# A graph network's layers on one core: the first round of each layer with VectorE's operands in accumulator banks, and edge weights spread by TensorE

## The chip, the cores and the metric

One NeuronCore of one Trainium2 chip. The metric is device time in microseconds (us) of one execution, from the first to the last instruction of the core with what lies around them. The kernel before took 9455.91 us, the median of 3 runs (9445.86 to 9458.88).

## The reference

A graph of 50,000 nodes with 128 features and 25,000 edges, sorted by destination. Four blocks follow each other, each ending in x = layernorm(x + block(x)): a graph convolution, a residual propagation network of five layers, a normalised convolution with edge features, and an attention block. The change lies in the second block. Its input has one cluster only (all nodes have the segment 0), so the node state that enters is one row for all. Cut to what matters:

```
def prop(z):                       # weighted sum over the edges
    return segment_sum(edge_weight[:, None] * z[src], dst)
for i in range(5):                 # layers
    z = h @ W[i] + b[i]
    x_start = prop(z)
    xi = h
    for _ in range(5):             # rounds
        xi = (prop(xi) + x_start) / 2.9
    out = gamma[i] * (xi - mean(xi)) / sqrt(var(xi) + 1e-5) + beta[i]
    h = where(out > 0, out, 0.01 * out)
```

## The kernel before, in words

**Edges as positions.** The 25,000 edges are cut into T = 200 tiles of 125 edges, each tile on 128 positions. Nodes that receive no edge all share one state, so the propagation works on a table of 200 x 128 positions in DRAM (`tabs`, three of them used in turn) and not on the nodes. The table `gidx` in SBUF holds, for each position, the row that its edge reads.

**Layers and rounds.** The first layer (l = 0) is worked out by scalars and doesn't take part here. Layers 1 to 4 each have NL = 5 rounds (k = 0 to 4), and each round has 50 groups of GR = 4 tiles, so 200 gathers. All engines run the same loops, each its own instruction stream, with semaphores between them (`l_ft`: transposes done, `l_sc`: scan done, `l_z`: node products done, `l_za`: their sum stored, `l_ev`: rows ready, `l_tab`: rows stored). Several of these semaphores start with a credit of 2, which is how an engine may run two groups ahead; most buffers have two halves, chosen by q % 2. The helper `lagged` makes TensorE and VectorE do the first part of group n + 1 before the second part of group n.

**One group of the first round (k = 0).**
- GpSimd (`l1_gather`, line 1018) issues one indirect DMA per tile: 128 rows of 512 bytes from the table into a ring G of 20 tiles. Every second group it first waits until TensorE has used the ring's older tiles. In the first round of a layer it also works out one power for the layer's coefficients after four gathers.
- TensorE (`forward`, lines 1368 and 1375) turns the four tiles (features on partitions) into a bank FT, and multiplies the group's own node rows HTR with the layer's weights into a bank ZB.
- ScalarE (`turned_act`, lines 1327 and 1331) applies the layer's scale and shift to the stored node rows (into HTR, that is HT or OT) and to the turned rows (into M). All of this is in SBUF but for the bank that it reads.
- VectorE (`scanned`, `leaky_nodes`, `rows_out`): leaky step on M (line 1408), leaky step on the next group's HTR (line 1400), product of M with the edge weights WR (line 1413), the running sum over the edges, restarted at each destination by the bytes in `keyrow` (the scan, line 1421, into UT or UO in turn), the bias added to ZB and stored in `big` (line 1426), and for the group before this one the sum of the bank BK with `big` into Y (line 1443).
- TensorE (`backward`, lines 1384 and 1386) makes BK from the scan's result: a product of a small table with the bias (512 columns) and four products with weights plus identity.
- SP (`l1_stores`, `l1_loads`) stores Y into the next table (line 995) and loads the weights of the group five groups ahead: 512 weights, spread by the DMA itself to all 128 partitions (line 985, 256 KB), and a short row table (line 986).

The next round's gathers wait until all stores of a round have landed.

**Inner rounds (k = 1 to 4).** The weights are in the matrix that TensorE multiplies the gathered rows with (line 1365), so the scan reads the bank FT directly; VectorE does only the scan and line 1443 (in k = 4 other steps, lines 1431 and 1434, for mean and variance).

**Before the layers**, a setup block sorts out keys and coefficients on VectorE, while ScalarE's queue fills a table of 25.6 MB with zeros and SP's queue stores the prepared rows (line 229), the weights among them, and waits for them at the block's end (line 232).

Of the kernel before, what the change touches and what calls it, by code (L numbers as in the profile page):

```python
# [7 lines left out]
P, D = 128, 128  # L8
N, E = 50000, 25000
TE = 125  # L10
T = E // TE
# [24 lines left out]
def build(nc, x0, src, dst, ea, ew, w0, b0, w1, b1, gamma, beta, w2, b2, we, be, coef, linw, linb, asrc, adst, out):  # L36
# [28 lines left out]
    def dram(name, shape, dt=F32):  # L65
        return nc.dram_tensor(name, shape, dt).ap()

    with ctx:
# [4 lines left out]
        w_d = dram("w_d", (T * P,))  # L73
# [64 lines left out]
        tcol = sb("tcol", [P, 1])  # L138
        mcol = sb("mcol", [P, 1])
# [54 lines left out]
        ZB = big[:, 8192:8192 + NJ * D]  # L194
        KEEP, VA, VB = [tview(k) for k in range(10, 13)]
# [7 lines left out]
        with nc.Block() as block:  # L203
            @block.sync
            def _(sp):
                sp.wait_ge(s_ms, 3)
                n = 0
                for g in range(2):
                    lo = g * TG * TE
                    for t_, v in ((DI, dst), (SI, src), (WF, ew)):  # L210
                        sp.dma_start(t_[:, g, 1:TE + 1],
                                     v[lo:lo + TG * TE].rearrange("(t e) -> t e", e=TE)).then_inc(s_ld, 16)
                        n += 1
                prev = dst[0:E].rearrange("(t e) -> t e", e=TE)
                with nc.allow_non_contiguous_dma(reason="one edge of each tile"):

                    sp.dma_start(DI[1:TG, 0, 0:1], prev[0:TG - 1, TE - 1:TE]).then_inc(s_ld, 16)
                    sp.dma_start(DI[:, 1, 0:1], prev[TG - 1:T - 1, TE - 1:TE]).then_inc(s_ld, 16)
                    sp.dma_start(DI[:, 0, TE + 1:TE + 2], prev[1:TG + 1, 0:1]).then_inc(s_ld, 16)
                    sp.dma_start(DI[0:TG - 1, 1, TE + 1:TE + 2], prev[TG + 1:T, 0:1]).then_inc(s_ld, 16)  # L220
                sp.wait_ge(s_ky, 1)
                sp.dma_start(keys_d.rearrange("(g t) i -> t g i", g=2), RT).then_inc(s_tp, 16)
                sp.wait_ge(s_tp, 16)
                flat = keys_d.rearrange("t i -> (t i)")
                sp.dma_start(keyrow[:, 0:T * P], flat.partition_broadcast(P)).then_inc(s_tp, 16)
                sp.dma_start(keyrow[:, T * P:TP * P], flat[0:U * P].partition_broadcast(P)).then_inc(s_tp, 16)
                sp.wait_ge(s_cf, 1)
                for row, v in ((coef_d[0, :], FA), (q_d, FB), (w_d, VB)):
                    sp.dma_start(row.rearrange("(g t i) -> t g i", g=2, i=P), v).then_inc(s_cs, 16)
                sp.dma_start(keep_d.rearrange("(g t) i -> t g i", g=2), KP8).then_inc(s_cs, 16)  # L230
                sp.wait_ge(s_tp, 48)
                sp.wait_ge(s_cs, 64)
# [17 lines left out]
            def _(dve):  # L250
# [51 lines left out]
                for again in range(2):  # L302
# [20 lines left out]
                    link(dve, "dve", nc.vector.tensor_copy(cin2.rearrange("p k g -> p (k g)"), PS[0:TG, 7, 0, 0:4]))  # L323
                nc.vector.memset(mv[:, 0, 0, 1:2], 0.0).then_inc(s_cf, 1)
# [575 lines left out]
        def positions(pool):  # L900
# [16 lines left out]
        FT_, BK_, ZB_ = (0, 1), (2, 3), (4, 5)  # L917
# [3 lines left out]
        l_w, l_wr, l_base, l_m, l_rows, l_keep, l_pad, l_first = (  # L921
            sem("l_" + n) for n in "w wr base m rows keep pad first".split())
# [57 lines left out]

        def l1_loads(sp, i, q):
            n = NB * i + q
            tile = n * GR
            c = q % NG
            sp.dma_start(WR[:, c, :], w_d[bass.ds(tile * P, GR * P)].partition_broadcast(P)).then_inc(l_wc[c], 16)
            sp.dma_start(QR[0:GR, c, :], q_d.rearrange("(t f) -> t f", f=P)[bass.ds(tile, GR), :]).then_inc(l_wc[c], 16)
# [334 lines left out]
        def turned_act(act, l):  # L1321

            for i, q in every_group(act):
                h, n, g = q % 2, (l - 1) * GPR + NB * i + q, group_no(l, 0, i, q)
                steady(act, n + 1, g + 3, g + 1)
                act.wait_ge(l_z, n + 1)
                nc.scalar.activation(HTR[h][:].rearrange("p s f -> p (s f)"), zt_at((NB * i + q) * GR), ACT.Identity,
                                     bias=tcol[:, 0:1], scale=scol[:, 0:1]).then_inc(l_hc, 1)
                act.wait_ge(l_ft, g + 3)
                act.wait_ge(l_sc, g + 1)  # L1330
                nc.scalar.activation(M[:, GR * h:GR * h + GR, :], PS[:, FT_[h], :, :], ACT.Identity,  # L1331
                                     bias=tcol[:, 0:1], scale=scol[:, 0:1]).then_inc(l_he, 1)
# [21 lines left out]
        def l1_pe(pe, l, k):  # L1354

            def forward(i, q):
# [13 lines left out]
                if k == 0:  # L1370
                    m = (l - 1) * GPR + n
                    pe.wait_ge(l_hl, m + 1)
                    pe.wait_ge(l_za, m + 1)
                    for j in range(GR):
                        ins = nc.tensor.matmul(PS[:, ZB_[h], j, :], HTR[h][:, j, :], wmat[:], start=True, stop=True)
                    ins.then_inc(l_z, 1)

            def backward(i, q):
# [3 lines left out]
                if k == 0:  # L1382
                    pe.wait_ge(l_wc[q % NG], 32 * (NB // NG * NI * (l - 1) + NB // NG * i + q // NG + 1))
# [10 lines left out]
        def l1_dve(dve, l, k):  # L1394
            last = k == NL - 1

            def leaky_nodes(i, q):
                u, n = HTR[q % 2][:].rearrange("p s f -> p (s f)"), (l - 1) * GPR + NB * i + q
                dve.wait_ge(l_hc, n + 1)
                nc.vector.scalar_tensor_tensor(u, u, 0.01, u, ALU.mult, ALU.max).then_inc(l_hl, 1)  # L1400

            def scanned(i, q):
# [3 lines left out]
                if k == 0:  # L1406
                    dve.wait_ge(l_he, n + 1)
                    nc.vector.scalar_tensor_tensor(half, half, 0.01, half, ALU.mult, ALU.max).then_inc(l_lr, 1)
# [3 lines left out]
                    dve.wait_ge(l_wc[q % NG], 32 * (NB // NG * NI * (l - 1) + NB // NG * i + q // NG + 1))  # L1412
                    nc.vector.tensor_tensor(half, half, WR[:, q % NG, :], ALU.mult).then_inc(l_mu, 1)
# [5 lines left out]
                if last:  # L1419
                    dve.wait_ge(l_zc, n + 1)  # L1420
                nc.vector.tensor_tensor_scan(S[h], keyrow[:, bass.ds(tile * P, GR * P)],  # L1421
                                             half if k == 0 else bank(FT_[h]), S[1 - h][:, GR * P - 1:GR * P],
                                             ALU.mult, ALU.add).then_inc(l_sc, 1)
                if k == 0:
                    dve.wait_ge(l_z, n + 3)
                    nc.vector.tensor_tensor(zt_at(tile).rearrange("p (s f) -> p s f", f=D), PS[:, ZB_[h], :, :],
                                            wide(bias, P, GR), ALU.add).then_inc(l_za, 1)
# [36 lines left out]
        NCOEF = 6  # L1464
# [7 lines left out]
        def coefficients(dve, l):  # L1472
# [14 lines left out]
            dve.wait_ge(l_col, v + 6)  # L1487

# [7 lines left out]
        with nc.Block() as block:  # L1496
# [44 lines left out]
            def _(dve):  # L1541
                dve.wait_ge(s_gb, 32)

                def layer(l):
# [24 lines left out]
                    else:  # L1569
# [3 lines left out]
                                                ident[:, 0:GR].unsqueeze(2).to_broadcast([P, GR, D]), ALU.mult)  # L1573
                        nc.vector.tensor_tensor(wplus[:], wmat[:], ident[:], ALU.add).then_inc(l_wr, 1)
                        for k in range(NL):
                            l1_dve(dve, l, k)
# [28 lines left out]
            def _(pe):  # L1605
                def layer(l):
# [9 lines left out]
                    pe.wait_ge(l_wr, l)  # L1616
                    for k in range(NL):
                        l1_pe(pe, l, k)
# [809 lines left out]
```

## Time and profile before

| | |
|---|---|
| median of 3 runs | 9455.91 us |
| the profiled execution, its own time | 9455.72 us |
| its span, first to last instruction | 9453.9 us |
| busy: GpSimd, TensorE, VectorE, ScalarE | 71, 61, 52, 26 per cent |
| first rounds of the four layers | 301.7, 301.4, 300.6, 299.9 us |
| second rounds of the four layers | 261.1, 261.5, 260.1, 260.2 us |

Busy shares are averages over stages with different limits, so they say little of one round; the rounds are read one by one, each from its first gather to the next round's first gather. In the profile PE is TensorE, PEld its weight loads, DVE VectorE, ACT ScalarE, POOL GpSimd and SP the engine that only issues DMAs. A row of the timeline has the start and the duration in us, engine, line, operation, what it writes and reads, how many instructions were merged into it, and in brackets how long the engine had been idle and what ended that.

### The profile page before, as it was taken

How to read it: one execution, taken by the hardware profiler on the slowest of the kernel's cores; microseconds unless marked ns; L12 is line 12 of the kernel's file. 1: busy time of each engine (PE TensorE's matmuls, PEld its weight loads, DVE VectorE, ACT ScalarE, POOL GpSimd, SP SyncE). 2: the span in 40 equal slices, each digit the busy share in tenths (PEclk: the TensorE clock that was granted, in tenths of full speed). 3: DMA queues.
4: the chain of work that ended last, by engine and by line, in shares of the span. 5: the costliest groups of instructions: out<-in, count | busy, mean ns of one | idle time of the engine just before them, and what ended most of it. 6: DMA issues, size and time to landing. Idle time of an engine off the chain costs nothing. (4 is left out here: it accounts for less than half of the span.)

```text
span 9453.9 us, 109668 instructions
## 1 busy us (share of the span) xinstructions
PE 5807.2 (61%) x24229; PEld 4281.7 (45%) x24229; DVE 4952.6 (52%) x12073; ACT 2449.6 (26%) x6228; POOL 6665.9 (71%) x6509
## 2 busy tenths in 40 slices
PE   4646556777775677765777765777751676730190
PEld 2436223555554555554555544555541565630170
DVE  5669665563334753335743345633347675630277
ACT  0116000222224222224222233222236112630006
POOL 4767674477777777777777777777777677977566
PEclk8765786775555765555855556855555787975555
DMA  3127101566664766654766666666656223631118
GB/s 146 43 89 264 29 2 26 110 119 100 101 104 98 129 111 99 101 100 103 137 102 101 101 100 115 124 101 105 101 100 226 83 67 119 248 125 29 20 32 330
DMA packets 472142, 1025.40 MB, mean 108 GB/s; under 512 B 146139, under 2 KB 179724, under 8 KB 471396
## 3 DMA queue, kind: packets, MB, share of 16 engines
q0 software_dynamic: 192032, 330.70, 29.6%
q1 hardware_dynamic: 262212, 589.56, 17.4%
q10 hardware_dynamic: 17664, 102.61, 2.6%
q8 instruction: 75, 1.23, 0.1%
q14 instruction: 159, 1.30, 0.0%
HBM read 562.28 MB, written 472.47 MB: 109 GB/s over the span
## 5 line engine op out<-in xcount | busy, mean ns | idle before, releaser
L1018 POOL DMA_INDIRECT G<-tab,gidx x4000 | 3960.3, 990 | 1617.0 <-issue 1408.4
L1365 PE MATMUL PS<-M,G 128*128 128x128 f32 x6400 | 2257.8, 476 | 1299.6 <-DMA G<-tab,gidx 902.2
L1365 PEld LDWEIGHTS PS<-M,G 128*128 128x128 f32 x6400 | 1549.4, 311 | 2032.7 <-DMA G<-tab,gidx 1451.9
L1313 ACT ACTIVATE M<-ident,wz 128x128 f32<-128x128 f32 x3200 | 1021.5, 390 | 2376.5 <-DVE UO L1421 1223.8
L1421 DVE TENSOR_TENSOR_SCAN UO<-keyrow,UT,PS 128x512 f32<-128x512 f32 (+1 forms) x400 | 511.8, 1279 | 1290.5 <-PE PS L1365 1290.5
L1421 DVE TENSOR_TENSOR_SCAN UT<-keyrow,UO,PS 128x512 f32<-128x512 f32 (+1 forms) x400 | 511.8, 1279 | 1190.4 <-PE PS L1365 1190.4
L758 ACT ACTIVATE big<-big,nb,rs 128x128 f32<-128x128 f32 x1173 | 461.3, 480 | 426.7 <-POOL nb L749 360.3
L1105 POOL DMA_INDIRECT Y<-pair_d,G x400 | 402.7, 1007 | 199.8 <-issue 130.6
L1443 DVE TENSOR_TENSOR Y<-PS,big 128x512 f32<-128x512 f32 x800 | 535.9, 670 | 14.0 <-PE PS L1390 7.5
L1390 PE MATMUL PS<-ident,UT 128*128 128x128 f32 x1600 | 422.5, 419 | 8.3 <-DVE UT L1421 8.3
L1390 PE MATMUL PS<-ident,UO 128*128 128x128 f32 x1600 | 423.1, 420 | 0.0
L1368 PE MATMUL PS<-ident,G 128*128 128x128 f32 x800 | 189.2, 308 | 358.3 <-DMA G<-tab,gidx 308.0
L1331 ACT ACTIVATE M<-PS,tcol,scol 128x512 f32<-128x512 f32 x200 | 155.5, 778 | 842.2 <-PE PS L1368 842.2
L1257 PE MATMUL PS<-big 128*128 128x400 f32 x800 | 323.6, 531 | 43.2 <-DVE G L1151 25.9
L1390 PEld LDWEIGHTS PS<-ident,UT 128*128 128x128 f32 x1600 | 343.0, 228 | 14.7 <-DVE UT L1421 14.7
L1390 PEld LDWEIGHTS PS<-ident,UO 128*128 128x128 f32 x1600 | 346.1, 229 | 0.0
L2270 PE MATMUL PS<-ident,cf 128*100 128x128 f32 x8 | 2.0, 426 | 517.4 <-DVE cf L2216 517.4
L450 POOL DMA_INDIRECT G<-in_x,ridx x200 | 207.6, 1038 | 157.5 <-DVE ridx L520 95.1
L2314 POOL DMA_INDIRECT agg<-Y,sidx x200 | 197.8, 989 | 153.5 <-DVE Y L2365 105.0
L902 POOL DMA_INDIRECT gidx<-lastpos,src_i x200 | 229.9, 1149 | 102.4 <-issue 67.3
L1368 PEld LDWEIGHTS PS<-ident,G 128*128 128x128 f32 x800 | 108.8, 148 | 418.9 <-DMA G<-tab,gidx 366.3
L1384 PE MATMUL PS<-cf 128*128 128x512 f32 x400 | 261.0, 741 | 14.6 <-DVE UT L1421 7.6
(500 smaller groups left out, 11173.4 us busy)
## 6 DMA issues: line engine op xcount, KB each, us to landing
tab<-Y SPq DMA_DIRECT2D x1050, 256.0 KB, 2.8
big<-agg SPq DMA_DIRECT2D x90, 832.0 KB, 8.2
G<-tab,gidx POOLq DMA_INDIRECT x4000, 3.8
WR<-w_d SPq DMA_DIRECT2D x200, 256.0 KB
big<-x SPq DMA_DIRECT2D x60, 832.0 KB, 4.9
xt_d<-big SPq DMA_DIRECT2D x30, 884.0 KB, 3.6
x2n<-big ACTq DMA_DIRECT2D x30, 838.5 KB, 3.5
big<-x2n SPq DMA_DIRECT2D x30, 838.5 KB, 5.4
```

The lines of the kernel that those rows point to most:

```text
L758: ins = nc.scalar.activation(X[0:np_, j, 0:D], V[0:np_, j, :], ACT.Identity, scale=rs[0:np_, s, j:j + 1], bias=nb[0:np_, s, j:j + 1])
L902: pool.indirect_dma_start(gidx[:, t:t + 1], None, lastpos, bass.IndirectOffsetOnAxis(ap=src_i[:, t:t + 1], axis=0)).then_inc(g_got, 16)
L1018: pool.indirect_dma_start(G[:, t % RG, 0:D], None, tab_in(k), bass.IndirectOffsetOnAxis(ap=gidx[:, t:t + 1], axis=0)).then_inc(l_got[t % R ...
L1105: pool.indirect_dma_start(GS[:, t, :], None, pair_d, bass.IndirectOffsetOnAxis(ap=G2[:, t:t + 1], axis=0)).then_inc(o_got, 16)
L1257: ins = nc.tensor.matmul(bank2(n % 2)[:, j, :], OH[:, 2 * n + j, :], CT, start=True, stop=True)
L1313: ins = nc.scalar.activation(M[:, GR * h + j, :], ident[:], ACT.Copy, scale=wz[:, bass.ds((NB * i + q) * GR + j, 1)])
L1365: ins = nc.tensor.matmul(PS[:, FT_[h], j, :], G[:, s, 0:D], M[:, GR * h + j, :], start=True, stop=True)
L1368: ins = nc.tensor.transpose(PS[:, FT_[h], j, :], G[:, s, 0:D], ident[:])
L1384: nc.tensor.matmul(bank(BK_[h]), QR[:, q % NG, :], BD, start=True, stop=False)
L1390: ins = nc.tensor.transpose(PS[:, BK_[h], j, :], UR[h][:, j, :], ident[:])
L1421: nc.vector.tensor_tensor_scan(S[h], keyrow[:, bass.ds(tile * P, GR * P)], half if k == 0 else bank(FT_[h]), S[1 - h][:, GR * P - 1:GR * P ...
L1443: nc.vector.tensor_tensor(group_of(Y, q % NG), PS[:, BK_[h], :, :], zt_at((NB * i + q) * GR).rearrange("p (s f) -> p s f", f=D), ALU.add). ...
```

## The change

The first round's VectorE steps get an operand in an accumulator bank each.
- **Leaky step.** With y = s x + t (s, t per feature), leaky(y) = 0.99 relu(y) + 0.01 s x + 0.01 t. ScalarE makes the first term (Relu with scale and shift times 0.99, from a new table `lk`); VectorE adds 0.01 s x; the constant 0.01 t goes into the product's scalar for gathered rows, and, multiplied with the layer's weights, into a new bias `bias_z` for node rows.
- **Node rows.** ScalarE writes its term into the bank ZB (which is free then), VectorE reads it there and the stored rows in SBUF.
- **Gathered rows.** VectorE reads FT (bank) and M (SBUF). The product reads M and a new bank V with the spread weights and writes V; the scan reads V.
- **Weights.** Setup splits each weight into three bfloat16 numbers whose sum is the weight. A group's load brings three rows of 512 (3 KB); TensorE multiplies them with a 3 x 128 table of ones into V.
- **Order.** On VectorE, line 1426's addition moves from behind the scan to between product and scan. On TensorE, the wait for the weight load moves from `backward` to `forward`.
- **Layer's start.** Four small VectorE steps for `lk`, one scaling, one TensorE product and one addition for `bias_z`.
- Tables, stores of rows and inner rounds are as they were.

```diff
-        w_d = dram("w_d", (T * P,))
+        w_d = dram("w_d", (3, T * P), BF16)
...
+        lk = sb("lk", [P, 4])
+        bias_z = sb("bias_z", [P, D])
+        ones_h = sb("ones_h", [3, P], BF16)
...
+        W3 = [big[0:TG, 4300 + P * k:4300 + P * k + P].bitcast(BF16).rearrange("p (g i) -> p g i", g=2) for k in range(3)]
...
-                for row, v in ((coef_d[0, :], FA), (q_d, FB), (w_d, VB)):
+                for row, v in ((coef_d[0, :], FA), (q_d, FB), (w_d[0, :], W3[0]), (w_d[1, :], W3[1]), (w_d[2, :], W3[2])):
...
-                sp.wait_ge(s_cs, 64)
+                sp.wait_ge(s_cs, 96)
...
+                nc.vector.memset(ones_h[:], 1.0)
+                for k in range(3):
+                    link(dve, "dve", nc.vector.tensor_copy(W3[k], VB))
+                    if k < 2:
+                        link(dve, "dve", nc.vector.tensor_copy(VA, W3[k]))
+                        link(dve, "dve", nc.vector.tensor_tensor(VB, VB, VA, ALU.subtract))
...
-        FT_, BK_, ZB_ = (0, 1), (2, 3), (4, 5)
+        FT_, BK_, ZB_, V_ = (0, 1), (2, 3), (4, 5), (6, 7)
...
-        l_w, l_wr, l_base, l_m, l_rows, l_keep, l_pad, l_first = (
-            sem("l_" + n) for n in "w wr base m rows keep pad first".split())
+        l_w, l_wr, l_base, l_m, l_rows, l_keep, l_pad, l_first, l_bz, l_bv, l_wp = (
+            sem("l_" + n) for n in "w wr base m rows keep pad first bz bv wp".split())
...
+        def weight_row(c):
+            return WR[0:3, c, 0:GR * P // 2].bitcast(BF16)
...
         def l1_loads(sp, i, q):
...
-            sp.dma_start(WR[:, c, :], w_d[bass.ds(tile * P, GR * P)].partition_broadcast(P)).then_inc(l_wc[c], 16)
+            sp.dma_start(weight_row(c), w_d[:, bass.ds(tile * P, GR * P)]).then_inc(l_wc[c], 16)
...
-                act.wait_ge(l_z, n + 1)
-                nc.scalar.activation(HTR[h][:].rearrange("p s f -> p (s f)"), zt_at((NB * i + q) * GR), ACT.Identity,
-                                     bias=tcol[:, 0:1], scale=scol[:, 0:1]).then_inc(l_hc, 1)
+                act.wait_ge(l_za, n + 1)
+                nc.scalar.activation(bank(ZB_[h]), zt_at((NB * i + q) * GR), ACT.Relu,
+                                     bias=lk[:, 1:2], scale=lk[:, 0:1]).then_inc(l_hc, 1)
...
-                nc.scalar.activation(M[:, GR * h:GR * h + GR, :], PS[:, FT_[h], :, :], ACT.Identity,
-                                     bias=tcol[:, 0:1], scale=scol[:, 0:1]).then_inc(l_he, 1)
+                nc.scalar.activation(M[:, GR * h:GR * h + GR, :], PS[:, FT_[h], :, :], ACT.Relu,
+                                     bias=lk[:, 1:2], scale=lk[:, 0:1]).then_inc(l_he, 1)
...
+                    pe.wait_ge(l_wc[q % NG], 32 * (NB // NG * NI * (l - 1) + NB // NG * i + q // NG + 1))
+                    nc.tensor.matmul(bank(V_[h]), ones_h[:], weight_row(q % NG), start=True, stop=True).then_inc(l_wp, 1)
...
-                    pe.wait_ge(l_wc[q % NG], 32 * (NB // NG * NI * (l - 1) + NB // NG * i + q // NG + 1))
...
             def leaky_nodes(i, q):
-                u, n = HTR[q % 2][:].rearrange("p s f -> p (s f)"), (l - 1) * GPR + NB * i + q
+                n = (l - 1) * GPR + NB * i + q
...
-                nc.vector.scalar_tensor_tensor(u, u, 0.01, u, ALU.mult, ALU.max).then_inc(l_hl, 1)
+                dve.wait_ge(l_z, n + 1)
+                nc.vector.scalar_tensor_tensor(HTR[q % 2][:].rearrange("p s f -> p (s f)"),
+                                               zt_at((NB * i + q) * GR), lk[:, 2:3], bank(ZB_[q % 2]),
+                                               ALU.mult, ALU.add).then_inc(l_hl, 1)
...
             def scanned(i, q):
...
-                    nc.vector.scalar_tensor_tensor(half, half, 0.01, half, ALU.mult, ALU.max).then_inc(l_lr, 1)
+                    nc.vector.scalar_tensor_tensor(half, bank(FT_[h]), lk[:, 2:3], half, ALU.mult,
+                                                   ALU.add).then_inc(l_lr, 1)
...
-                    dve.wait_ge(l_wc[q % NG], 32 * (NB // NG * NI * (l - 1) + NB // NG * i + q // NG + 1))
-                    nc.vector.tensor_tensor(half, half, WR[:, q % NG, :], ALU.mult).then_inc(l_mu, 1)
+                    dve.wait_ge(l_wp, n + 1)
+                    nc.vector.scalar_tensor_tensor(bank(V_[h]), half, lk[:, 3:4], bank(V_[h]), ALU.add,
+                                                   ALU.mult).then_inc(l_mu, 1)
+                    dve.wait_ge(l_z, n + 3)
+                    nc.vector.tensor_tensor(zt_at(tile).rearrange("p (s f) -> p s f", f=D), PS[:, ZB_[h], :, :],
+                                            wide(bias_z, P, GR), ALU.add).then_inc(l_za, 1)
...
-                                             half if k == 0 else bank(FT_[h]), S[1 - h][:, GR * P - 1:GR * P],
+                                             bank(V_[h] if k == 0 else FT_[h]), S[1 - h][:, GR * P - 1:GR * P],
...
-                if k == 0:
-                    dve.wait_ge(l_z, n + 3)
-                    nc.vector.tensor_tensor(zt_at(tile).rearrange("p (s f) -> p s f", f=D), PS[:, ZB_[h], :, :],
-                                            wide(bias, P, GR), ALU.add).then_inc(l_za, 1)
...
-        NCOEF = 6
+        NCOEF = 7
...
+            nc.vector.tensor_scalar(lk[:, 0:1], scol[:], 0.99, None, ALU.mult)
+            nc.vector.tensor_scalar(lk[:, 1:2], tcol[:], 0.99, None, ALU.mult)
+            nc.vector.tensor_scalar(lk[:, 2:3], scol[:], 0.01, None, ALU.mult)
+            nc.vector.tensor_scalar(lk[:, 3:4], tcol[:], 0.01, None, ALU.mult).then_inc(l_col, 1)
+            dve.wait_ge(l_col, v + 7)
...
+                        nc.vector.tensor_scalar(HT[:, 0, :], ones[:], lk[:, 3:4], None, ALU.mult)
...
+                        dve.wait_ge(l_bz, l)
+                        nc.vector.tensor_tensor(bias_z[:], PS[:, BK_[1], 0, :], bias[:], ALU.add).then_inc(l_bv, 1)
+                        dve.wait_ge(l_bv, l)
...
+                    pe.wait_ge(l_ev, round_of(l, 0) * GPR + 2)
+                    nc.tensor.matmul(PS[:, BK_[1], 0, :], HT[:, 0, :], wmat[:], start=True, stop=True).then_inc(l_bz, 1)```
```

## Rows read from the trace of the kernel before

**Rows 1.** The page's groups of instructions: count | busy us, mean ns | idle before

```profile
PE 5807.2 (61%) x24229; PEld 4281.7 (45%) x24229; DVE 4952.6 (52%) x12073; ACT 2449.6 (26%) x6228; POOL 6665.9 (71%) x6509
...
L1018 POOL DMA_INDIRECT G<-tab,gidx x4000 | 3960.3, 990 | 1617.0 <-issue 1408.4
```

**Rows 2.** Windows, gather line alone: four first rounds, then four second rounds; sums

```profile
1757.20:2058.90 301.70, 228.03 (x200) 0.86 0.73 132
...
sum 1203.60, POOL 905.56; mean POOL 226.39
...
2058.90:2320.00 261.10, 190.33 (x200) 0.50 0.60 101
...
sum 1042.90, POOL 758.90; mean POOL 189.73
```

**Rows 3.** Timeline of two groups of a first round

```profile
1879.89 1.28 DVE L1421 TENSOR_TENSOR_SCAN UT<-keyrow,UO,M 128x512 f32<-128x512 f32 x1 [0.25 <-DVE M L1413]
...
1880.78 1.16 POOL L1018 DMA_INDIRECT G<-tab,gidx  x1 [0.31 <-issue]
...
1881.09 0.67 DVE L1426 TENSOR_TENSOR big<-PS,bias 128x512 f32 x1
...
1881.68 0.68 DVE L1443 TENSOR_TENSOR Y<-PS,big 128x512 f32<-128x512 f32 x1
...
1882.24 0.95 POOL L1018 DMA_INDIRECT G<-tab,gidx  x1 [0.30 <-issue]
...
1882.65 1.02 PE L1384 MATMUL PS<-cf 128*128 128x512 f32 x2
1882.66 0.69 DVE L1408 SCALAR_TENSOR_TENSOR M<-M 128x512 f32<-128x512 f32 x1 [0.31 <-ACT M L1331]
...
1883.36 0.69 DVE L1400 SCALAR_TENSOR_TENSOR HT<-HT 128x512 f32<-128x512 f32 x1
...
1883.50 1.38 POOL L1018 DMA_INDIRECT G<-tab,gidx  x1 [0.30 <-issue]
...
1883.97 0.68 DVE L1413 TENSOR_TENSOR M<-M,WR 128x512 f32<-128x512 f32 x1
...
1885.00 1.28 DVE L1421 TENSOR_TENSOR_SCAN UO<-keyrow,UT,M 128x512 f32<-128x512 f32 x1 [0.34 <-DVE M L1413]
1885.18 1.86 POOL L1018 DMA_INDIRECT G<-tab,gidx  x1 [0.30 <-issue]
```

**Rows 4.** Timeline of an inner round

```profile
2102.65 1.28 DVE L1421 TENSOR_TENSOR_SCAN UT<-keyrow,UO,PS 128x512 f32<-128x512 f32 x1 [3.01 <-PE PS L1365]
2102.99 0.95 POOL L1018 DMA_INDIRECT G<-tab,gidx  x1 [0.30 <-issue]
...
2103.84 0.67 DVE L1443 TENSOR_TENSOR Y<-PS,big 128x512 f32<-128x512 f32 x1
...
2104.24 0.95 POOL L1018 DMA_INDIRECT G<-tab,gidx  x1 [0.31 <-issue]
```

**Rows 5.** Timeline of the third block: gather beside scaled VectorE steps

```profile
7561.49 1.07 DVE L1771 SCALAR_TENSOR_TENSOR big<-big,PS 128x128 f32<-128x128 f32 x4
...
7562.16 0.94 POOL L1694 DMA_INDIRECT G<-x2n,ridx  x1 [0.30 <-issue]
```

**Rows 6.** Waits of a first round: us in total, times, longest

```profile
DVE M L1408 <- ACT M L1331: 56.3, 35, 4.3
```

**Rows 7.** Window of the same round: PE, PEld, DVE, ACT, POOL busy, PEclk, DMA share, GB/s

```profile
1757.00:2059.00 302.00, 210.55 (x1100) 158.33 (x1100) 222.92 (x309) 76.87 (x108) 228.63 (x202) 0.86 0.72 131
```

**Rows 8.** Timeline of that round's end

```profile
2051.27 0.69 DVE L1413 TENSOR_TENSOR M<-M,WR 128x512 f32<-128x512 f32 x1
...
2052.08 1.28 DVE L1421 TENSOR_TENSOR_SCAN UT<-keyrow,UO,M 128x512 f32<-128x512 uint8 x1
...
2058.99 0.95 POOL L1018 DMA_INDIRECT G<-tab,gidx  x1 [12.56 <-DMA tab<-Y]
```

**Rows 9.** SP's waits in the setup

```profile
SPq L232 <- DMA keep_d<-big: 15.2, 1, 15.2
```

More of the change, by code:

```diff
@@ L1616, in layer @@
                     pe.wait_ge(l_wr, l)
+                    pe.wait_ge(l_ev, round_of(l, 0) * GPR + 2)
+                    nc.tensor.matmul(PS[:, BK_[1], 0, :], HT[:, 0, :], wmat[:], start=True, stop=True).then_inc(l_bz, 1)
                     for k in range(NL):
```

## The prediction

> **What bounds the kernel now.** I read the page's busy lines first, then the windows of the gather line round by round, then the timeline of one stretch. The page shows no engine above 71 per cent, and the highest is GpSimd, nearly all of it the 4000 gathers of line 1018, 0.99 us each [rows 1]. A gather issue is followed at once by the next: the 0.30 us before each is "issue", not a wait [rows 3, 4]. So a round of 200 gathers is paced by GpSimd, and the question is what one gather takes. In the second rounds of the four layers it takes 758.90 / 800 = 0.949 us; in the first rounds, the only ones that the change touches, 905.56 / 800 = 1.132 us [rows 2]. The first rounds last 1203.6 us together, the second ones 1042.9 [rows 2]: of the 160.7 us between them, 905.56 - 758.90 = 146.7 us lie in longer gather issues.
>
> The timeline says what lengthens them. The gather at 1880.78 starts under the scan of 1879.89, takes 1.16 us and ends 0.77 us after that scan; the one at 1885.18 starts under the next scan, takes 1.86 and ends 0.76 after it; the one at 1883.50 starts under the step of line 1400, takes 1.38 and ends 0.83 after that; the one at 1882.24, with none of these at its start, takes 0.95 [rows 3]. So a gather passes a point some 0.15 us after its start (0.95 less about 0.8) where it waits until VectorE's running instruction is over. Which instructions hold it? In the first round, scan (bytes of keyrow and M) and lines 1400, 1408 and 1413 (M, HT, OT, WR) read two tensors in SBUF. Line 1443 reads one accumulator bank and one SBUF tensor and holds nothing: the gather at 2104.24 starts under it and takes 0.95 [rows 4]. The decisive pair is the inner round's scan: the same scan on the same engine, 1.28 us, but with its second input in a bank; the gather at 2102.99 lies under it and takes 0.95 [rows 4]. So it is two inputs in SBUF that hold a gather, not the scan as such, and not VectorE being busy.
>
> Here the Trainium skill, "SBUF — State Buffer", section "Who interferes with whom", gives a rule and a counter-rule. It says that a VectorE instruction with two SBUF inputs contends with a GpSimd instruction that reads SBUF: rows 3 and 4 agree (up to 0.91 us above 0.95). It also says that plain two-input steps were seen not to stall transfers that GpSimd issues; the gather of 1.38 us behind line 1400 speaks against that. What the counter-rule would make of the sum is the first rival.
>
> **The change part by part.** *Leaky steps, product, scan (four VectorE instructions of each of 200 groups).* Lines 1408, 1400, 1413 and the scan each get one operand in a bank; the product also writes its bank. None has two SBUF inputs any more. Three of them take a per-partition scalar from SBUF besides; the nearest row is line 1771, one SBUF tensor, one scalar, one bank: the gather at 7562.16 starts within its four instructions (7561.49 to 7562.56) and takes 0.94 [rows 5]. So all of the lengthening goes: -146.7 us, if nothing else is late. The bounds are 0 and -146.7; I take the whole, because the inner rounds have the same scan and line 1443 beside the gathers and show 0.949.
>
> *What is late next: VectorE.* A group's gathers will come every 4 x (0.949 + 0.30) = 5.0 us instead of 5.75 (1.132 + 0.30 = 1.43 each). VectorE's group now, from scan to scan [rows 3]: 1.20 to line 1426, 0.59 to 1443, 0.98 to 1408 (0.31 of it waiting for ScalarE), 0.70 to 1400, 0.61 to 1413, 1.03 to the scan: 5.11. The last 1.03 holds the wait for the product's end. In the new order line 1426's addition stands between product and scan and covers that wait: 0.70 + 0.61 + 0.60 + 0.60 + 1.20 + 0.59 = 4.30 us without waits. ScalarE's results are what VectorE waits for, 56.3 us in this round or 1.1 us a group [rows 6], so it has data-starved slack now and keeps 0.7 of it. For steps with a bank I take the durations of 1443 and 1426 (0.67 to 0.68) [rows 3]; a step that reads and writes one bank has no row. Its bounds: 0.67, or twice that if reads and writes took turns; even then 4.97. I take 0.67.
>
> *TensorE* gets one product more per group, three bfloat16 rows by 512 columns, between the transposes and the node products, and the wait for the weights moves to it. Behind it stand the node products and the backward products; VectorE needs them only at line 1426 and 1443. Price: at most one of line 1384's two products of the same 512 columns, 1.02 / 2 = 0.51 us [rows 3], at least 0; I take 0.51. TensorE is busy 210.55 / 50 = 4.21 us a group at a granted clock of 0.86 [rows 7]; 4.72 is under 5.0. Gathers run up to three groups ahead (ring of 20 tiles), so this costs nothing; if the cover were gone it would be 0.51 x 200 = 102. ScalarE keeps two activations a group, (76.87 / 50 = 1.5 us) [rows 7], one of them now into a bank: hidden up to twice its time.
>
> *Weight loads.* 200 loads of 256 KB become 3 KB each, at the same place in SP's queue behind the table stores, the same number of issues, five groups ahead. SP is not what gathers wait for. Worth 0 to a few us at the round's end; I take 0.
>
> *Round's end.* After the last product the scan now waits behind line 1426's addition. Today 0.81 us lie between line 1413 and the scan, of the 12.56 us in which GpSimd waits for the last stores [rows 8]; then 0.61 + 0.60 = 1.21. +0.4 us x 4 = +1.6.
>
> *Layer's start.* Four one-column steps, one 128x128 scaling, one product and one addition stand before VectorE's first step, at most some 2 us a layer. GpSimd is filling its ring of 20 tiles meanwhile (16 gathers x 1.25 = 20 us before it looks at TensorE): 0.
>
> *Setup.* Three row stores of 200 short pieces instead of one. SP waits 15.2 us for the last of today's four such stores, 3.8 each [rows 9]; two more cost at most 7.6, and nothing if the zero fill beside them ends last. The fill slows those four stores, and the two more come mostly after it: I take 2. Seven small VectorE steps before them are hidden, since the stores stand behind the key broadcast.
>
> Sum: 9455.72 (this execution's own time, 0.2 under the median of 9455.91) - 146.7 + 1.6 + 2 = **9313 us**, 1.5 per cent faster.
>
> **Rivals.** *Only the scan is freed* (5 in 100): the plain steps go on holding gathers, because a per-partition scalar counts as an SBUF input, or because their part has another cause. Of the 1.55 us above 0.95 in the four gathers of rows 3, 1.12 are the scans' (0.21 + 0.91), 72 per cent. Saved: 106 instead of 147, 9354 us. For it: the scalars are new in this round. Against: rows 5. This is also what the skill's counter-rule would make of it.
>
> *VectorE becomes the bound* (6): bank steps are slower than 1443, or waits don't overlap. At 5.4 us a group it is 0.4 x 200 = 80 us later: 9393. For it: slack is only 0.7 us of 5.0. Against: 1443 and 1426 read banks at 0.67.
>
> *TensorE becomes the bound, and the kernel slower* (3): the node products, backward products and the new product, at the lower clock of 1.2 GHz, which the inner rounds show throughout (0.50) [rows 2]. 4.21 x 0.86 = 3.62 us at full clock, 7.24 at half, with the product some 7.7: (7.7 - 5.0) x 200 = +540, 9853 us. It decides from 5.75 us a group, where today's pace is lost. For it: those 0.50. Against: in the inner rounds TensorE has less to do a group; in this one it holds 0.86 with gaps, and shorter gaps come with the change.
>
> **How the numbers follow.** Forecast 86 in 100, rivals 5, 6 and 3. The likeliest case's own range is 9300 to 9335: less at the round's ends, or the setup at 7.6 and scalars that cost a little. The range that should hold it 8 times in 10 reaches toward the first rival: 9296 to 9350. About 0.2 per cent (19 us) is what a measurement can tell from no change. Faster by more: 0.94 (forecast, first rival and most of the second). Within: 0.02 (the second at 5.65 us a group). Slower: 0.04 (the third and its neighbours).
>
> **What would show it.** Gathers of the first rounds with a sum near 759 us instead of 905.56, none much above 0.95 under the scan; first rounds of about 265 us; GpSimd's idle time there still "issue". Against the steps: GpSimd waiting for TensorE's transposes in the first round (VectorE or TensorE late); a VectorE group over 5.0 us; the product's step over 0.7; a gather of 1.1 us under a leaky step (first rival); a granted clock near 0.5 in the first rounds (third). Wrong altogether would be 0.95 us gathers with rounds still near 300.

## The result and the profile after

The changed kernel takes 9316.83 us (median of 4 runs, 9314.84 to 9330.09), the kernel before, run beside it, 9451.85 (4 runs, 9445.86 to 9458.88). The ratio is 0.986, 95% interval 0.9848 to 0.9872. The profiled execution took 9316.6 us with a span of 9314.8; the forecast for it was 9313.

The page of the changed kernel, its busy line and the gathers' group (count | busy us, mean ns | idle before), which answer [rows 1]:

```profile
PE 5800.6 (62%) x24437; PEld 4242.1 (46%) x24437; DVE 4972.5 (53%) x12109; ACT 2443.4 (26%) x6228; POOL 6525.2 (70%) x6509
...
L1032 POOL DMA_INDIRECT G<-tab,gidx x4000 | 3817.1, 954 | 1621.5 <-issue 1417.0
```

The gathers lost 3960.3 - 3817.1 = 143.2 us, about as much as the execution (139). Where they lost it is in the windows of the gather line (us, busy, count, PEclk, DMA share, GB/s), the first of the four first rounds and their sum, then the same of the second rounds; they answer [rows 2]:

```profile
1758.70:2024.70 266.00, 190.58 (x200) 0.93 0.64 101
...
sum 1060.30, POOL 760.41; mean POOL 190.10
...
2024.70:2286.50 261.80, 190.27 (x200) 0.51 0.65 100
...
sum 1043.70, POOL 758.54; mean POOL 189.63
```

The first rounds' gathers fell from 905.56 to 760.41 us and are now as long as the second rounds' (758.54). Of the few long gathers that are left, the longest are one at each layer's start, 1.31 to 1.42 us; each starts under line 1596, which reads `bias` and `ident` in SBUF, and ends 0.82 to 0.84 us after it. The time outside the gathers, round sum less gather sum, was 298.0 us and is 299.9. Keep this difference in mind: it is what the experiments below split.

The timeline of one group of a first round, answering [rows 3]:

```profile
1866.14 0.69 DVE L1435 TENSOR_TENSOR big<-PS,bias_z 128x512 f32 x1
...
1866.38 0.95 POOL L1032 DMA_INDIRECT G<-tab,gidx  x1 [0.30 <-issue]
...
1866.74 1.27 DVE L1444 TENSOR_TENSOR_SCAN UT<-keyrow,UO,PS 128x512 f32<-128x512 f32 x1
1867.64 0.95 POOL L1032 DMA_INDIRECT G<-tab,gidx  x1 [0.30 <-issue]
...
1869.79 0.75 DVE L1426 SCALAR_TENSOR_TENSOR M<-PS,lk,M 128x512 f32<-128x512 f32 x1 [1.19 <-ACT M L1345]
1870.14 0.95 POOL L1032 DMA_INDIRECT G<-tab,gidx  x1 [0.30 <-issue]
1870.59 0.75 DVE L1416 SCALAR_TENSOR_TENSOR HT<-big,lk,PS 128x512 f32<-128x512 f32 x1
...
1871.25 0.75 DVE L1432 SCALAR_TENSOR_TENSOR PS<-M,lk,PS 128x512 f32<-128x512 f32 x1
1871.39 0.95 POOL L1032 DMA_INDIRECT G<-tab,gidx  x1 [0.30 <-issue]
```

Each kind of step now has a gather beside it that takes 0.95 us: under the scan (1867.64), a leaky step (1870.14) and the product (1871.39). In [rows 3] the gathers under a leaky step and under the scan took 1.38 and 1.86. The per-partition scalar that these steps read from SBUF holds nothing.

The same round in the window of all engines (answering [rows 7]), VectorE's wait for ScalarE (answering [rows 6]) and the new product's group:

```profile
1758.70:2024.70 266.00, 206.38 (x1152) 146.96 (x1152) 227.81 (x314) 75.39 (x108) 191.17 (x201) 0.93 0.64 101
```

```profile
DVE M L1426 <- ACT M L1345: 24.2, 40, 1.5
```

```profile
L1387 PE MATMUL PS<-WR,ones_h 3*128 3x512 bf16 x50 | 19.9, 398 | 0.0
```

VectorE is busy 227.81 / 50 = 4.56 us a group of 266.0 / 50 = 5.32, TensorE 4.13 at a granted clock of 0.93; the wait for ScalarE fell from 56.3 to 24.2 us. No engine became late: GpSimd waits 1.8 us in all for TensorE in this round.

Last, what the DMA queues did in this round (queue: packets, MB, share of 16 engines; then issues with the median us to landing):

```profile
q0 software_dynamic: 6400, 13.12, 50.4%
...
tab<-Y SPq DMA_DIRECT2D x50, 256.0 KB, 3.4
G<-tab,gidx POOLq DMA_INDIRECT x200, 4.0
```

### The profile page after: what moved, and what is told of

It reads as the page before. It is cut to its first block and busy times, and to the rows that moved or that the text cites. A ratio compares the mean times of both kernels' runs of the same rounds, so it can differ in the third digit from the quotient of the medians.

```text
span 9314.8 us, 110526 instructions
## 1 busy us (share of the span) xinstructions
PE 5800.6 (62%) x24437; PEld 4242.1 (46%) x24437; DVE 4972.5 (53%) x12109; ACT 2443.4 (26%) x6228; POOL 6525.2 (70%) x6509
## 5 line engine op out<-in xcount | busy, mean ns | idle before, releaser
L1032 POOL DMA_INDIRECT G<-tab,gidx x4000 | 3817.1, 954 | 1621.5 <-issue 1417.0
L1444 DVE TENSOR_TENSOR_SCAN UO<-keyrow,UT,PS 128x512 f32<-128x512 f32 (+1 forms) x500 | 639.2, 1278 | 1274.8 <-PE PS L1379 1274.8
L1444 DVE TENSOR_TENSOR_SCAN UT<-keyrow,UO,PS 128x512 f32<-128x512 f32 (+1 forms) x500 | 639.1, 1278 | 1211.3 <-PE PS L1379 1211.3
L1345 ACT ACTIVATE M<-PS,lk 128x512 f32<-128x512 f32 x200 | 155.4, 777 | 703.4 <-PE PS L1382 700.1
L2344 POOL DMA_INDIRECT agg<-Y,sidx x200 | 197.3, 986 | 152.1 <-DVE Y L2395 103.0
L1732 POOL DMA_INDIRECT agg<-Y,sidx x200 | 200.0, 1000 | 93.9 <-issue 52.0
```

Of the source, the lines that this page charges most:

```text
L1032: pool.indirect_dma_start(G[:, t % RG, 0:D], None, tab_in(k), bass.IndirectOffsetOnAxis(ap=gidx[:, t:t + 1], axis=0)).then_inc(l_got[t % R ...
L1732: pool.indirect_dma_start(agg, bass.IndirectOffsetOnAxis(ap=sidx[:, j:j + 1], axis=0), Y[:, j, :], None, bounds_check=last_node, oob_is_er ...
```

## The experiments

The theory after the result: the whole gain is gathers that VectorE no longer holds. The rivals: the plain steps or the removed weight loads have their own share. The experiments undo or add one thing at a time. All numbers together (first rounds: sums over four, from the windows of the gather line; "rest" is rounds less gathers; DMA share and GB/s of the first round of layer 1; the last column is the median less that of the kernel before run beside it). The windows are those of the one execution that was traced, which lies up to 20 us from its kernel's median (e2: 9412.6 against 9392.5), so windows and medians can be compared only that closely:

| kernel | gathers | rest | rounds | DMA, GB/s | to before |
|---|---|---|---|---|---|
| before | 905.6 | 298.0 | 1203.6 | 0.73, 132 | |
| changed | 760.4 | 299.9 | 1060.3 | 0.64, 101 | -135 |
| e2, scan holds | 847.4 | 299.4 | 1146.7 | 0.43, 94 | -56 |
| e1, only scan freed | 799.4 | 374.9 | 1174.3 | 0.88, 136 | -23 |
| e4, only product holds, 256 KB loads | 788.0 | 382.9 | 1170.9 | 0.87, 135 | -25 |
| e3, 192 KB unread loads | 762.5 | 412.4 | 1174.9 | 0.83, 124 | -25 |
| e11, the same, own rows | 760.4 | 381.1 | 1141.5 | 0.85, 127 | -45 |
| e13, 96 KB unread loads | 761.6 | 360.6 | 1122.1 | 0.81, 112 | -83 |
| e12, leaky steps and scan hold, no wide loads | 872.8 | 295.4 | 1168.2 | 0.45, 93 | -13 |
| e9, order back | 760.5 | 300.2 | 1060.7 | 0.62, 101 | -137 |

**The scan alone (e1).** The kernel before; the product writes a bank and the scan reads it, nothing else.

```diff
-...tensor_tensor(half, half, WR[:, q % NG, :], ALU.mult)...
+...tensor_tensor(bank(V_[h]), half, WR[:, q % NG, :], ALU.mult)...
...
-...half if k == 0 else bank(FT_[h])...        # input of the scan
+...bank(V_[h] if k == 0 else FT_[h])...
```

> The kernel before with one operand moved: the product of M and the spread weights goes to an accumulator bank, and the first round's scan reads it there. The leaky steps and the product still read two SBUF tensors, the 256 KB weight loads stay. Theory (two SBUF inputs hold a gather until the instruction ends): the scan's part goes, some 72 per cent of 146.7 us, so 9346 us (9325 to 9365) and first-round gathers of about 800 us in sum instead of 905.6; the leaky steps go on holding. Rival (the weight transfers lengthen the gathers): no change, 9452. Rival (only scans hold): the whole 147, 9305.

Measured: 9424.85 us, ratio 0.9976 (0.9966 to 0.9986). The gathers did what was expected, 799 us; the time did not, it fell by 23 us instead of 100 and lies far outside my range. The gathers of the first rounds, summed:

```profile
sum 1174.30, POOL 799.39; mean POOL 199.85
```

The rest grew by 77 us: this kernel still loads 256 KB a group. Something else came to the front.

**The scan held again (e2).** The changed kernel; the product's output goes back to SBUF, so the scan reads two tensors there.

```diff
-...scalar_tensor_tensor(bank(V_[h]), half, lk[:, 3:4], bank(V_[h]), ALU.add, ...
+...scalar_tensor_tensor(half, half, lk[:, 3:4], bank(V_[h]), ALU.add, ...
...
-...bank(V_[h] if k == 0 else FT_[h])...       # input of the scan
+...half if k == 0 else bank(FT_[h])...
```

> The changed kernel with one operand moved back: the product is written to M in SBUF, and the first round's scan reads it there beside the bytes of keyrow. All else as changed. Theory: the scan holds again, +80 to +125 us, about 9420; gathers under a scan up to 1.9 us, none long elsewhere; the first-round sum about 860. Rival (weight transfers): no change, 9317. Rival (order of VectorE's steps made the gain): no change.

Measured: 9392.52 us, ratio 0.9937 (0.9921 to 0.9954), 79 us of the gain gone (-56 against -135), a little under the 80 that I had as the least. Gathers +86.9 us, the rest unmoved at 299.4:

```profile
sum 1146.70, POOL 847.35; mean POOL 211.84
```

Holds alone, without loads, cost about what they add to the gathers.

**The loads alone (e3, e11, e13).** The changed kernel with a second load beside the 3 KB of weights, into partitions that nothing reads; TensorE waits for it as for the weights. e3: 192 KB, one source row for all partitions. e11: the same size from rows of their own. e13: 96 KB.

```diff
...
+sp.dma_start(WR[32:P, c, :], q_d[...].partition_broadcast(P - 32)).then_inc(l_wc[c], 16)    # e3
+sp.dma_start(WR[32:P, c, :]..., x0[0:T * P]...[32:P, bass.ds(tile, GR), :])...   # e11
+sp.dma_start(WR[32:80, c, :], q_d[...].partition_broadcast(48)).then_inc(l_wc[c], 16)       # e13
...
```

> The changed kernel with transfers added that nobody reads: at each group's weight load 192 KB more, 2 KB to each of 96 partitions, three quarters of what the old weight load moved, and TensorE waits for them as for the weights. Theory: no change in the gathers, 9317 within 10 us. Rival (weight transfers lengthen gathers): at least three quarters of 147 come back, 9427 or more.

> The changed kernel, with a 192 KB load beside each group's 3 KB weight load again (into 96 partitions that nothing reads), but each partition's 2 KB now comes from rows of its own of an input in device memory, where the unread loads of the run before, and the weight loads of the kernel before, read one and the same 2 KB for all partitions. Theory (the bytes and packets of the loads fill the DMA engines, wherever they come from): the same loss again, some +106 us against the changed kernel, 9423, from 9400 to 9445; the gathers' issues in the first rounds unchanged, sum 755 to 768 us, late landings, GpSimd waiting for TensorE. Rival (96 partitions reading the same address is what is slow): most of the loss goes, 9317 to 9345, landings of gathers near 4 us.

> The changed kernel with unread loads of half the size (48 partitions, 96 KB a group, one source row for all). Theory (the DMA engines are a queue near its limit: busy share 0.64 without loads, 0.83 with 192 KB): less than half of the 106 us, since at half the load there is still room; +20 to +50, 9337 to 9367, central 9350. Rival (each extra load costs SP's queue or a ring a fixed time, whatever its size): +90 to +110, 9405 to 9430. The gathers' issues sum to 755 to 768 us in the first rounds by both.

Measured: 9423.27 us (ratio 0.9971, 0.9958 to 0.9983), 9407.68 (0.9958, 0.9941 to 0.9974) and 9369.96 (0.9912, 0.9896 to 0.9929). e3 refuted what I expected of it: no gather is longer, and yet 110 us of the gain are gone. The sums of the first rounds, e3 and then e13:

```profile
1759.80:2055.80 296.00, 191.20 (x200) 0.87 0.83 124
...
sum 1174.90, POOL 762.50; mean POOL 190.62
```

```profile
sum 1122.10, POOL 761.55; mean POOL 190.39
```

The DMA view of e3's first round: the sixteen engines' busy tenths in 40 slices, the gathers' queue, the landings:

```profile
DMA  5446988999999999899855799999999999995112
...
q0 software_dynamic: 6400, 13.12, 58.0%
...
tab<-Y SPq DMA_DIRECT2D x50, 256.0 KB, 7.3
G<-tab,gidx POOLq DMA_INDIRECT x200, 8.7
```

The same slices of the changed kernel's round:

```profile
DMA  3324665555665665655667798798676687988832
```

The reader is to see nines from the eighth slice on, but for a dip in the middle, where the changed kernel has fives and sixes in the first half and sixes to nines in the second: gathers land after 8.7 us instead of 4.0, stores after 7.3 instead of 3.4. Where the round grows is in GpSimd's waits, for the last stores at the round's end and for TensorE's transposes, in e3 and then in the changed kernel:

```profile
POOL G L1033 <- DMA tab<-Y: 35.0, 1, 35.0
...
POOL G L1033 <- PE PS L1383: 10.8, 12, 6.5
```

```profile
POOL G L1032 <- DMA tab<-Y: 14.3, 1, 14.3
...
POOL G L1032 <- PE PS L1382: 1.8, 6, 0.3
```

Over the four first rounds the waits for stores grow from 55.6 to 115.4 us and those for transposes from 6.3 to 61.9, together as much as the rest. So the transfers were a second limit just behind the first. Whether the late gathers or the late loads delay TensorE first was not separated: in e3's round TensorE also waits 19.7 us for the small load that stands behind the 192 KB. e11 says that most of it is the traffic, not 96 partitions reading one address: 90 of 110 us remain when each reads its own (the two were run in different sets and the intervals of their ratios overlap, so the other 20 are not certain). e13 missed its range by 3 us: half the load costs 52 us, half the loss, so there was no free room under the limit as I had thought.

**The product held, weights loaded wide (e4).** The changed kernel without TensorE's spread: 256 KB loads, and the product reads M and WR in SBUF.

```diff
...
-...scalar_tensor_tensor(bank(V_[h]), half, lk[:, 3:4], bank(V_[h]), ALU.add, ...
+...scalar_tensor_tensor(bank(V_[h]), half, lk[:, 3:4], WR[:, q % NG, :], ALU.add, ...
...
```

> The changed kernel without TensorE's spreading: the weights come as 256 KB loads as before, and the product reads M and these weights, both in SBUF, and writes a bank. Leaky steps and scan read banks as changed. Theory: the product's 0.7 us hold gathers: +5 to +40 us over 200 groups, so 9322 to 9357, with long gathers only under the product. Rival (only scans hold, plain two-input steps don't): 9317 and no gather above 1 us. Rival (weight transfers): all 147 back, 9464.

Measured: 9423.2 us, ratio 0.9967 (0.9956 to 0.9979), outside my range of 9322 to 9357. Two costs lie in one kernel, and its timeline shows both:

```profile
1874.71 2.05 PE L1384 MATMUL PS<-wmat,HT 128*128 128x128 f32 x8 [5.05 <-DMA cf<-q_d]
...
1880.96 0.95 POOL L1026 DMA_INDIRECT G<-tab,gidx  x1 [9.88 <-PE PS L1376]
...
1891.20 0.76 DVE L1425 SCALAR_TENSOR_TENSOR PS<-M,lk,WR 128x512 f32<-128x512 f32 x1
1891.24 1.53 POOL L1026 DMA_INDIRECT G<-tab,gidx  x1 [0.30 <-issue]
```

At 1891.24 a gather starts under the product and ends 0.81 us after it (1892.77 against 1891.96): a plain step with two SBUF inputs holds it, as in [rows 3]; gathers +27.6 us in all. At 1874.71 TensorE has waited 5.05 us for the small load that stands behind the 256 KB in SP's queue, and at 1880.96 a gather has waited 9.88 us for TensorE: that is the loads, and it is the larger part, +83 us in the rest.

**The missing corner (e12).** The kernel before with only the weights' spread: no wide loads, all holds but the product's.

```diff
...
+nc.tensor.matmul(bank(V_[h]), ones_h[:], weight_row(q % NG), start=True, stop=True)...
...
-nc.vector.tensor_tensor(half, half, WR[:, q % NG, :], ALU.mult)...
+nc.vector.tensor_tensor(half, half, bank(V_[h]), ALU.mult)...
```

> The kernel before, with the weights spread by TensorE (3 KB loads, three exact rows, the product reads them in a bank) and nothing else changed: leaky steps, product's output and scan stay in SBUF. So the loads are gone, the holds are not. Theory (two limits one behind the other: a held gather paces the round at 1.43 us, the DMA engines only below that): the first rounds' gathers still sum to 890 to 906 us and the time stays where it was, 9440 to 9455, though the DMA share of the first round falls from 0.72 to about 0.6. Rival (the two costs add up; the loads alone cost 80 to 106 us also under held gathers): 9345 to 9370.

Measured: 9440.03 us, ratio 0.9989 (0.9979 to 0.9999). Its DMA view:

```profile
q0 software_dynamic: 6400, 13.12, 31.4%
...
G<-tab,gidx POOLq DMA_INDIRECT x200, 3.6
```

The engines' share is 0.45 and the gathers land early, and it helps by 13 us (1 to 20 by the interval): the held gathers pace the round. Taking the loads away alone gives 13 us, taking the holds away and leaving loads of 192 KB some 25 (e3), both together 135. The gathers sum to 873, below my 890 to 906. About 3.5 us of that is the freed product; the rest is under the scan: put down to the VectorE instruction that runs 0.15 us after a gather's start, 190 gathers there lose 76 us above 0.949 each, 192 in the kernel before 110. Why they meet the scans at a better place I did not settle. Its runs spread (9429.5 to 9455.7), and the traced one, 9431.3, is near their fast end: its first rounds are 35 us shorter than those of the kernel before, so 13 us is a rough figure.

**The rule by itself (e6, e7) and where else it holds (e10).** The changed kernel once more as their measure (a1), and one more step in each group of the inner rounds, whose output nothing reads: two SBUF inputs (e6), or one of them a bank (e7). In e10 ScalarE copies the scan's output into a bank in each layer's last round, and the step that read keyrow and S there reads the bank.

```diff
...
+nc.vector.tensor_tensor(WR[:, h, :], BD, zt_at(tile), ALU.add)...            # e6
...
+nc.vector.tensor_tensor(WR[:, h, :], bank(ZB_[0]), zt_at(tile), ALU.add)...  # e7
...
+nc.scalar.copy(bank(V_[q % 2]), S[q % 2]).then_inc(l_vc, 1)                  # e10
...
-...scalar_tensor_tensor(mk, keyrow[...], 1.0, S[h], ...
+...scalar_tensor_tensor(mk, keyrow[...], 1.0, bank(V_[h]), ...
```

> The changed kernel once more, as the measure for the three runs beside it: 9310 to 9325 us.

> The changed kernel with one more VectorE step per group in rounds 2 to 4 of each layer, 600 in all, behind the scan: an addition of two tensors in SBUF whose output nothing reads. The inner rounds have no such step now and their gathers show 0.95 us. Theory (a plain step with two SBUF inputs holds the gather beside it until it ends): the gathers of these twelve rounds lengthen by 0.02 to 0.18 us a group, +10 to +110 us in all, central +54 (by what lines 1400 and 1408 cost a group in the kernel before), 9327 to 9427. Rival (plain steps hold nothing, only scans do): gathers stay at 0.95, within 8 us.

> The same added step of the same size and place, but with one input in an accumulator bank. Theory (only two SBUF inputs hold): gathers of the twelve rounds stay at 0.95 us, time within 8 us of the changed kernel, 9309 to 9325. Rival (a busier VectorE by itself slows the gathers, or the round): the same loss as with two SBUF inputs, +10 to +110.

> The changed kernel, and in the last round of each layer ScalarE copies the scan's output to a bank too, so that VectorE's step there, which read keyrow and S in SBUF, reads a bank. Theory (two inputs in SBUF hold a gather): the last rounds' gathers fall from some 781 us in the four rounds to 759, and the time by 15 to 23 us, 9294 to 9302. Rival (the lengthened gathers of these rounds have another cause, or the copy's wait takes its place): within 8 us of the changed kernel.

Measured, beside a kernel before of 9463.26 us in the same set of runs: a1 9331.82 (ratio 0.9859, 0.9844 to 0.9874), e6 9348.02 (0.988, 0.9865 to 0.9896), e7 9328.78 (0.9859, 0.9844 to 0.9875), e10 9313.97 (0.9846, 0.9832 to 0.9859). In this set before and changed both took 10 to 15 us longer than in the others, so the three are read against a1. The sum of the gathers' windows in the twelve inner rounds, first a1, then e6 and e7, each with one pair of its timeline ahead of its sum:

```profile
sum 3136.40, POOL 2281.72; mean POOL 570.43
```

```profile
2161.89 0.67 DVE L1449 TENSOR_TENSOR WR<-cf,big 128x512 f32<-128x512 f32 x1
2161.93 1.46 POOL L1032 DMA_INDIRECT G<-tab,gidx  x1 [0.30 <-issue]
```

```profile
sum 3156.10, POOL 2311.80; mean POOL 577.95
```

```profile
2102.85 0.67 DVE L1449 TENSOR_TENSOR WR<-PS,big 128x512 f32<-128x512 f32 x1
2102.96 0.95 POOL L1032 DMA_INDIRECT G<-tab,gidx  x1 [0.30 <-issue]
```

```profile
sum 3136.20, POOL 2281.91; mean POOL 570.48
```

The two steps have the same place, size and duration. The one with two SBUF inputs makes its gather 1.46 us long, ending 0.83 after it, and adds 30.1 us to the gathers and 16 to the time; the one with a bank adds nothing. The mechanism is settled for plain steps; my 54 us for e6 was too high, 30 us in the gathers, of which 10 are won back between them (the rounds grow by 19.7). In the last rounds, a1 and then e10:

```profile
sum 1057.60, POOL 781.07; mean POOL 195.27
```

```profile
sum 1038.00, POOL 760.50; mean POOL 190.12
```

e10 takes away the 20.6 us by which these rounds' gathers were still longer, and is 17.9 us faster than a1 in the medians; the runs of the two do not overlap (9308.81 to 9324.08, 9325.14 to 9332.84), though the intervals of the two ratios do. In its set it is the fastest, ahead of before and changed.

**The order (e9).** The changed kernel with line 1435's addition behind the scan again.

```diff
-dve.wait_ge(l_z, n + 3)    # and the addition: ahead of the scan
...
+dve.wait_ge(l_z, n + 3)    # and the addition: behind it
...
```

> The changed kernel with line 1435's addition back behind the scan, where it stood before. Theory (VectorE has some 0.5 us a group to spare and nobody waits for the addition's place): within 8 us of the changed kernel, 9309 to 9325; the round's ends shorter by 0.5 us each. Rival (the scan's wait for the product's end, no longer covered, makes VectorE the limit): VectorE's group over 5.0 us, 0.3 x 200 = +60, 9377.

Measured: 9315.91 us, ratio 0.986 (0.9843 to 0.9876): no difference, and none in the rest either (300.2 against 299.9 us), so the round's ends did not get shorter.

## Why the prediction was right, and the step that was not

- *Held gathers, -146.7 us.* Measured -145.2 (905.6 to 760.4). That two SBUF inputs hold a gather, plain steps included, is shown by e2, e4, e6 against e7, and e10. The Trainium skill, "SBUF — State Buffer", section "Who interferes with whom", says that `tensor_tensor` was seen not to stall transfers that GpSimd issues; the gathers of 1.46 us in e6 (`tensor_tensor`) and 1.53 in e4 (`scalar_tensor_tensor`) say otherwise for these indirect ones, and here the measurement decides. The first rival falls with the changed kernel's own gathers, which no step with a per-partition scalar lengthens.
- *VectorE, 4.30 us a group.* 4.56. The bank steps with a per-partition scalar take 0.75 us, not 0.67; the product, which reads and writes one bank, is no slower than the others. Slack of 0.7 us hid it, and the second rival stayed away.
- *TensorE, 0.51 us.* 0.398, hidden; the clock rose from 0.86 to 0.93 in this round instead of falling to 0.50, against the third rival.
- *Weight loads, "Worth 0 to a few us at the round's end; I take 0".* This step failed. Alone they are worth some 13 us (e12). But once nothing holds the gathers, loads of 192 KB take back 110 of the 135 us (e3), or 90 from rows of their own (e11); beside the 256 KB loads and some holds, the rest of the rounds grows by 77 and 83 us (e1, e4). I asked what is late next and named VectorE; it would have been the transfers. The sum came out right because the change removes both, and no term of it says that the first saving needs the second: so far the number was luck. Had the change freed the scan alone, I should have said 9346 and seen 9425, as e1 did. The row was there: a DMA share of 0.73 over 301.7 us becomes 0.73 x 301.7 / 266 = 0.83 at the new pace [rows 2]. That is no proof of a limit, but a reason to ask; the loaded kernels reach 0.81 to 0.88 in rounds of 282 to 296 us and no kernel carried such loads in 266.
- *Round's end, +1.6.* The rounds' rest grew by 1.9 us, but e9, with the old order, has the same; and a1, e6, e7, e9 and e10, whose first rounds do the same work, show 298.8 to 302.2. So a term of this size is neither shown nor refuted.
- *Setup, +2.* The first gather starts at 1758.7 instead of 1757.2: +1.5. But with the same setup e9 starts at 1756.7 and a1 at 1762.5, so this too lies within the scatter.

## What to carry to other kernels

When a stall on the path is to go, scale every other resource's busy share to the new pace, DMA included: a share that looks easy at the old pace may be the next bound, and the busy time itself can grow with the pace (below). Two edits that give 13 and 25 us alone can give 135 together. Beside a stream of indirect gathers, let no VectorE instruction read two tensors in SBUF: put one operand in an accumulator bank. Read a gather's length and the time between gathers apart; they had different causes here.

## What the runs showed that I had not expected

The DMA share doesn't follow the bytes. The same 6400 gather packets of 13.12 MB kept the sixteen engines busy for quite different times in the first round of layer 1 (their share times the round, us):

| | no wide loads | wide loads |
|---|---|---|
| gathers held | e12: 0.314 x 287.6 = 90 | before: 0.449 x 301.7 = 135 |
| gathers not held | changed: 0.504 x 266.0 = 134 | e13: 0.617 x 281.8 = 174; e3: 0.580 x 296.0 = 172 |

Each of the two, loads beside them and gathers that follow each other without holds, makes the packets take longer, well before the share reads full. The rate alone doesn't order them: the kernel before moved 132 GB/s and e13 112, with 135 and 174 us. All queues together, before and e1 move the same 39.69 MB in this round and keep the engines busy for 0.73 x 301.7 = 220 and 0.88 x 292.6 = 257 us. So a busy share that is only scaled to a new pace can come out too low.

The Trainium skill, "DMA: Bandwidth & Descriptors", section "SWDGE vs HWDGE vs iDMA", says that an engine takes turns between queues that GpSimd feeds and those of the other engines; that fits gathers that slow down as loads join, but no run separated turns from a limit in memory, and it doesn't bear on the 90 and 134 us without wide loads. That is left open.
